# Decoder layers on 8 cores: head weights prepared at other points and in two banks, and sums, queries and keys moved within the units

**Trace summary.** How to read it: one execution, slowest core, us unless ns; L and a number is a source line. 1 busy time by engine, 2 the same in 40 slices (tenths; PEclk the granted TensorE clock), 3 DMA queues, 4 the chain that set the end, 5 groups by cost and what they waited for, 6 DMA issues and landing times.

```text
span 549.0 us, 10074 instructions; the slowest of 8 cores (542.9 to 549.0 us)
## 1 busy us (share of the span) xinstructions
PE 497.3 (91%) x3854; PEld 358.1 (65%) x3854; DVE 337.5 (61%) x634; ACT 228.8 (42%) x631; POOL 265.8 (48%) x251
## 2 busy tenths in 40 slices
PE   3989898997999899879979999999999999999996
PEld 3856566876767677756546567765567656655685
DVE  0476766567247667766675668566774776666133
ACT  1623442126235565315555533455343464444300
POOL 8154520142474320107876857358464286577501
PEclk9999999999779999989999999999999999999999
DMA  7950000012112222700000000000000000000000
GB/s 201 293 137 1 2 1 1 1 34 69 35 35 71 71 84 71 242 1 0 1 1 2 2 1 1 1 4 6 2 1 1 0 9 1 0 2 1 2 1 15
DMA packets 13010, 19.27 MB, mean 35 GB/s; under 512 B 2367, under 2 KB 9232, under 8 KB 12834
## 3 DMA queue, kind: packets, MB, share of 16 engines
q1 hardware_dynamic: 12962, 18.62, 11.9%
HBM read 18.20 MB, written 0.41 MB: 34 GB/s over the span
## 4 chain that ended last, share of the span: by engine, by line
PE 69%; DVE 18%; ACT 6%; issue 3%; DMA 1%; POOL 1%; SPq 0%; POOLq 0%; DVEq 0%; ACTq 0%
PE psum L590 66%; DVE pmax L1376 4%; DVE drec L1386 2%; PE psum L679 2%; ACT probsT L957 1%; ACT prob_ring L957 1%; DMA a_bo<-in_L_attn_bo 1%; DVE xf_tok L1168 1%; PE psum L793 1%; DVE attn L1168 1%; DVE q_hm L1370 1%; DVE kblock L1323 1%; PE psum L628 1%; DVE stat L1160 1%; PE psum L769 1%
## 5 line engine op out<-in xcount | busy, mean ns | idle before, releaser
L957 ACT ACTIVATE prob_ring<-psum 120x400 f32<-120x400 f32 (+2 forms) x224 | 100.3, 467 | 136.1 <-PE psum L590 133.9
L1521 POOL TENSOR_TENSOR scores<-scores,prob_ring 120x800 f32<-120x800 f32 x63 | 118.5, 1880 | 37.7 <-ACT prob_ring L957 32.9
L1376 DVE TENSOR_REDUCE pmax<-psum 100x2 f32<-100x960 f32 (+1 forms) x96 | 106.9, 1154 | 15.5 <-PE psum L590 15.2
L590 PE MATMUL psum<-prob_ring,ctx_tok 120*64 120x200 f32 (+1 forms) x768 | 76.4, 342 | 0.0
L590 PE MATMUL psum<-q_hl,hid 128*120 128x400 f16 (+1 forms) x192 | 67.8, 353 | 5.2 <-ACT prob_ring L957 5.0
L590 PE MATMUL psum<-hid,q_hl 128*100 128x480 f16 (+1 forms) x192 | 56.4, 375 | 14.2 <-DVE pmax L1376 11.4
L590 PEld LDWEIGHTS psum<-prob_ring,ctx_tok 120*64 120x64 f32 (+1 forms) x768 | 51.4, 138 | 21.6 <-issue 9.5
L590 PEld LDWEIGHTS psum<-q_hl,hid 128*120 128x120 f16 (+1 forms) x192 | 25.2, 131 | 36.8 <-ACT prob_ring L957 21.8
L590 PE MATMUL psum<-q_hm,kblock 65*121 65x400 f16 (+1 forms) x144 | 48.0, 334 | 0.0
L1444 POOL TENSOR_TENSOR kblock<-expq,rows_sb 128x400 f16<-128x400 f16 x32 | 26.5, 853 | 40.6 <-PE psum L590 28.2
L1521 POOL TENSOR_TENSOR scores<-prob_ring 121x800 f32<-121x800 f32 x16 | 30.1, 1883 | 31.0 <-ACT prob_ring L957 30.6
(11 more groups left out here) (186 smaller groups left out, 903.8 us busy)
## 6 DMA issues: line engine op xcount, KB each, us to landing
prob_ring<-in_head_w SPq DMA_DIRECT2D x16, 288.0 KB, 2.8
f_W<-in_L_ffn_W SPq DMA_DIRECT2D x2, 1024.0 KB, 11.1
prob_ring<-in_head_w SPq DMA_DIRECT2D x16, 96.0 KB, 2.8
ctx_tok<-in_ctx SPq DMA_DIRECT2D x4, 360.0 KB
a_weights<-in_a_weights SPq DMA_DIRECT2D x1, 1024.0 KB
prob_ring<-in_head_w SPq DMA_DIRECT2D x16, 64.0 KB, 2.9
f_W<-in_L_ffn_w_gate SPq DMA_DIRECT2D x1, 1024.0 KB, 8.0
a_weights<-in_L_ffn_w_up SPq DMA_DIRECT2D x1, 1024.0 KB, 10.0
```

What stands on the lines that cost most here:

```text
L590: return nc.tensor.matmul(out, lhsT, rhs, start=start, stop=stop)
L957: return nc.scalar.activation(out, in_, func, **kw)
L1376: V.tensor_reduce(pmax[:, 2 * heads:2 * heads + 2, piece:piece + 1], w[0:T, :, 0:chunk_at((piece + 1) * CPIECE) - chunk_at(piece * CPIECE) ...
L1521: G.tensor_tensor(psums[0:K, :, :], old[0:K, :, :], prob[g % 4][0:K, :, :], ALU.add)\
```

**Starting point.**

- median of 3 runs: 566.31 us (553.98 to 606.21)
- the profiled execution's own time: 550.82 us
- its span on the slowest core (the cores: 542.9 to 549.0): 549.0 us
- TensorE busy: 497.3 us, 91%
- VectorE busy: 337.5 us, 61%
- GpSimd busy: 265.8 us, 48%
- ScalarE busy: 228.8 us, 42%
- chain that ended last: TensorE 69%, VectorE 18%, ScalarE 6%

**Computes.**

```python
x = _layernorm(x + _L0_attn_ref(x, ...))
x = _layernorm(x + _L0_xattn_ref(x, ctx_512, ...))
x = _layernorm(x + _L0_ffn_ref(x, W1, W2))
x = _layernorm(x + _L1_attn_ref(x, w_norm, w_qkv, w_out))        # the rounds "a1"
x = _layernorm(x + _L1_xattn_ref(x, ctx_512, ...))               # the units
x = _layernorm(x + _L1_ffn_ref(x, w_gate, w_up, w_down))

# x: (32, 100, 256), ctx_512: (32, 1444, 64)
def _L1_xattn_ref(hidden_q, kv_c, Wq, w_kc_q, w_kc_kv, W_qr, W_kr, Wo):
    q_hk = (hidden_q @ Wq.T).reshape(b, s, H, K)                 # H 16, K 128
    q_big = jnp.einsum('bshk,hkq->bshq', q_hk, w_kc_q)           # q 192
    kv_rope = kv_c * cos[None] + _rotate_half(kv_c) * sin[None]
    q_r = jnp.einsum('bshq,hqr->bhsr', q_big, W_qr)              # r 64
    k_r = jnp.einsum('bld,hdr->bhlr', kv_rope, W_kr)
    scores = jnp.einsum('bhsr,bhlr->bhsl', q_r, k_r)
    attn = jax.nn.softmax(scores, axis=-1)
    ctx_c = jnp.einsum('bhsl,bld->bhsd', attn, kv_rope)
    ctx_lat = jnp.einsum('bhsd,hkd->bshk', ctx_c, w_kc_kv)
    return ctx_lat.reshape(b, s, H * K) @ Wo.T
```

**Modification.** The 48 preparing steps get a new order, in which the steps of two heads alternate, and new points: the first 32 stand between the third norm and the second self attention's first scores, behind stages of all four slots, the other 16 in the rounds. Even heads use bank 1, odd heads bank 3, where before every head used both, and a head waits for the head before the last to be stored, not for the last. The numbers of fillers are cut. In the units the sums move from step 1 to step 3, the query from the last step to the one before it, the output and the feed-forward one step later, the keys from steps 1, 2, 3 to 2, 4, 5, the row of ones to its own item, and at step 0 the maximum stands ahead of both chunks. The first query takes bank 0.

```diff
--- before.py
+++ after.py
@@ -349,14 +349,24 @@
         ROTATE_STEPS = range(6, 30, 3)
 
         ROUND_AT = "hid_b"
-        PREP_FROM = "ln3"
-        PREP_TO = "out_a1"
-        PREP_SLOTS = (1, 3)
-        prep_points = [(stage, j) for stage, j in front_order() if j in PREP_SLOTS
-                       and FRONT.index(PREP_FROM) <= FRONT.index(stage) < FRONT.index(PREP_TO)]
-        PREPARE = {prep_points[n * len(prep_points) // (3 * HX)]: n for n in range(3 * HX)}
-        assert len(PREPARE) == 3 * HX
-
+
+
+        PREP_ORDER = [(0, 0), (0, 1)] + [step for h in range(HX) for step in ((h + 1, 0), (h, 2), (h + 1, 1)) if step[0] < HX]
+        PREP_DENSE = 32
+
+        def prep_between(first, end, slots):
+            return [(stage, j) for stage, j in front_order() if j in slots
+                    and FRONT.index(first) <= FRONT.index(stage) < FRONT.index(end)]
+
+        def prep_spread(points, steps):
+            return {points[n * len(points) // len(steps)]: step for n, step in enumerate(steps)}
+
+        PREPARE = {**prep_spread(prep_between("ln3", ("a1", 0, "scores"), range(SLOTS)), PREP_ORDER[:PREP_DENSE]),
+                   **prep_spread(prep_between(("a1", 0, "scores"), "out_a1", (1, 3)), PREP_ORDER[PREP_DENSE:])}
+        assert len(PREPARE) == 3 * HX == len(PREP_ORDER)
+
+        def head_bank(h):
+            return psum[:, 1 + 2 * (h % 2), :]
 
         def half_sem(name, j):
 
@@ -382,8 +392,8 @@
 
 
 
-        FILL = {"ln3": 1, "normed": 2, "quant_x": 3, "quant_xT": 1, "qkv1": 1, "rope": 2, "low1": 2, "qT1": 1, "kT1": 1,
-                "kT1_pause": 3, ("a1", 0, "scores"): 2, ("a1", 1, "scores"): 2, "quant_o": 3, "out_a1": 2}
+        FILL = {"normed": 1, "quant_x": 2, "rope": 1, "low1": 1, "kT1_pause": 2, ("a1", 0, "scores"): 2, ("a1", 1, "scores"): 1,
+                "quant_o": 3, "out_a1": 2}
         FILL_TURN, FILL_QUERY, FILL_MAX, FILL_ROW, FILL_CHUNK = 4, 4, 2, 4, 4
         EARLY_KEYS = {(("a1", 2 * n, "values"), SLOTS - 1): n for n in range(NPIECE)}
         EARLY_BANKS = (4,)
@@ -426,6 +436,7 @@
         def maxima_of(U, lo, hi):
             return [("max", U, k) for k in range(lo, hi)]
 
+        KEYS_AT = (2, 4, 5)
         FFN = [("gate", 0), ("up", 0), ("gate", 1), ("up", 1)]
 
         def between(U, p):
@@ -435,16 +446,16 @@
             j, u = divmod(U, UNITS)
             if U + 1 < NU:
                 uses += [maxima_of(U + 1, k, k + 1) for k in range(MAX_AT[p], MAX_AT[p + 1])]
-            if p == 3 and u == 0 and j > 0:
+            if p == 4 and u == 0 and j > 0:
                 uses.append([("out", j - 1, 0)])
-            if u == 1 and j > 0 and p == 0:
+            if u == 1 and j > 0 and p == 1:
                 uses.append([("flip", j - 1, 0)])
-            if u == 1 and 0 < j < SLOTS - 1 and 0 < p <= len(FFN):
-                uses.append([(FFN[p - 1][0], j - 1, FFN[p - 1][1])])
+            if u == 1 and 0 < j < SLOTS - 1 and 1 < p <= 1 + len(FFN):
+                uses.append([(FFN[p - 2][0], j - 1, FFN[p - 2][1])])
             if u == 2 and 0 < j < SLOTS - 1 and p == 1:
                 uses.append([("down", j - 1, 0)])
-            if u == UNITS - 2 and 1 <= p <= NPIECE and j < SLOTS - 1:
-                uses.append([("keys", j + 1, p - 1)])
+            if u == UNITS - 2 and p in KEYS_AT and j < SLOTS - 1:
+                uses.append([("keys", j + 1, KEYS_AT.index(p))])
             if p == 0 and u == UNITS - 2 and j + 1 < SLOTS:
                 uses.append([("turn", j + 1, 0)])
             return uses
@@ -464,19 +475,22 @@
             if p < PAIRS - 1:
                 first, second, rest = uses[0] if uses else [], uses[1] if len(uses) > 1 else [], \
                     [use for group in uses[2:] for use in group]
-                items = chunks[:1] + first + chunks[1:] + second + pairs
-                items += [("sums", U - 1, 0)] if p == 1 and U >= 1 else []
-                items += rest + late
+                items = first + chunks + second if p == 0 else chunks[:1] + first + chunks[1:] + second + pairs
+                items += [("sums", U - 1, 0)] if p == 3 and U >= 1 else []
+                items += rest
+                items += [("query", U + 2, 0)] if p == PAIRS - 2 and U + 2 < NU else []
+                items += late
             else:
                 items = [("row", U + 1, 0)] if U + 1 < NU else []
-                items += [("query", U + 2, 0)] if U + 2 < NU else []
                 items += pairs + chunks[:1] + [("context", U, 0)] + chunks[1:] + everything + late
+            if (u, p) == (UNITS - 1, 0) and j < SLOTS - 1:
+                items.append(("ones", j + 1, 0))
             if j > 0 and (u, p) in NORM_AT and (j < SLOTS - 1 or u == 0):
                 items.append((NORM_AT[u, p], j - 1, 0))
             return items
 
 
-        NORM_AT = {(0, 3): "ln5", (0, 4): "ln5_end", (2, 1): "final", (2, 3): "final_end"}
+        NORM_AT = {(0, 4): "ln5", (0, 5): "ln5_end", (2, 1): "final", (2, 3): "final_end"}
 
         def opening():
 
@@ -519,7 +533,11 @@
         switch = ITEMS.index(("front_end", SLOTS - 1, 0))
         before, last_in, bank_of, first_use = {}, {}, {}, {}
         held = None
+        FIRST_QUERY = ("query", 0, 0)
+        before[FIRST_QUERY], first_use[FIRST_QUERY], bank_of[FIRST_QUERY] = [], [], SCORE[:1]
         for at, item in enumerate(ITEMS):
+            if item == FIRST_QUERY:
+                continue
             if item in numbers and item not in bank_of or item[0] == "out_begin":
                 free = [b for b in WORK if b != held and (at > switch or b not in LATE_BANKS)]
                 banks = [(b, b + 1) for b in free if b + 1 in free] if item[0] == "max" else [(b,) for b in free]
@@ -598,28 +616,30 @@
                 for _ in range(2 * n):
                     mm(psum[:, ACC, 0:2 * P], ident_b[:], filler)
 
-            def prepare_head(n):
-
-                h, third = divmod(n, 3)
+            def prepare_head(h, third):
+
                 i = h % 2
                 at = h % 2 * LAT
+                bank = head_bank(h)
                 if third == 0:
                     pe.wait_ge(sem(f"head_weights{i}"), 16 * 3 * (h // 2 + 1))
-                    if h >= 1:
-                        pe.wait_ge(sem("head_stored"), h)
+                    if h == 1:
+                        pe.wait_ge(sem("wscale"), 1)
+                    if h >= 2:
+                        pe.wait_ge(sem("head_stored"), h - 1)
                     for c in range(2):
-                        last = mm(psum[0:QH, 1, c * LAT:(c + 1) * LAT], qrT_h[i][:, c * QH:(c + 1) * QH], krT_h[i])
+                        last = mm(bank[0:QH, c * LAT:(c + 1) * LAT], qrT_h[i][:, c * QH:(c + 1) * QH], krT_h[i])
                     last.then_inc(sem("qrkr"), 1)
                 elif third == 1:
-                    mm(psum[at:at + LAT, 3, 0:D], kckv_h[i], woT_h[i])
                     pe.wait_ge(sem("qrkr_sb"), h + 1)
+                    mm(bank[at:at + LAT, 3 * LAT:3 * LAT + D], kckv_h[i], woT_h[i])
                     for c in range(2):
-                        last = mm(psum[0:KX, 1, 2 * LAT:3 * LAT], kcqT_h[i][:, c, :], qrkr[i][:, c, :], c == 0, c == 1)
+                        last = mm(bank[0:KX, 2 * LAT:3 * LAT], kcqT_h[i][:, c, :], qrkr[i][:, c, :], c == 0, c == 1)
                     last.then_inc(sem("cqk"), 1)
                 else:
                     pe.wait_ge(sem("cqk_sb"), h + 1)
                     for c in range(DC):
-                        last = mm(psum[:, 3, D + c * LAT:D + (c + 1) * LAT], wq_h[i][:, c * P:(c + 1) * P], cqk[i])
+                        last = mm(bank[:, c * LAT:(c + 1) * LAT], wq_h[i][:, c * P:(c + 1) * P], cqk[i])
                     last.then_inc(sem("head_weights_used"), 1)
 
             def flip(out, src, dtype=F32):
@@ -945,7 +965,7 @@
                 front(j, stage)
                 fill(FILL.get(stage, 0))
                 if (stage, j) in PREPARE:
-                    prepare_head(PREPARE[stage, j])
+                    prepare_head(*PREPARE[stage, j])
                 if (stage, j) in EARLY_KEYS:
                     early_keys(EARLY_KEYS[stage, j])
             pe.wait_ge(sem("head_stored"), HX)
@@ -963,23 +983,23 @@
                 act.wait_ge(sem("wabs_qkv"), 1)
                 run(wtmp[:, :, 0:D], w_out[:], ACT.Abs, accum_out=wstat[:, 1:2]).then_inc(sem("wabs"), 1)
 
-            def prepare_head(n):
-
-                h, third = divmod(n, 3)
+            def prepare_head(h, third):
+
                 i = h % 2
                 at = h % 2 * LAT
+                bank = head_bank(h)
                 if third == 0:
                     act.wait_ge(sem("qrkr"), h + 1)
-                    run(qrkr[i].rearrange("p c d -> p (c d)"), psum[0:QH, 1, 0:2 * LAT]).then_inc(sem("qrkr_sb"), 1)
+                    run(qrkr[i].rearrange("p c d -> p (c d)"), bank[0:QH, 0:2 * LAT]).then_inc(sem("qrkr_sb"), 1)
                 elif third == 1:
                     act.wait_ge(sem("cqk"), h + 1)
```

(10 more changed lines are left out.)

**Effect.** The edit cost 3.9% of the run time.

The changed kernel takes 575.27 us (median of 4 runs, 572.71 to 593.64) against 560.14 us for the kernel before (553.54 to 606.21 over 4 runs, with the ones told above). The ratio is 1.0387, with a 95% interval from 1.0345 to 1.0429: 3.9% slower, where 542 us had been forecast. Both medians hold disturbed executions, which this ratio and those of the experiments leave out (the one for the steps at the points of before is left with two executions of five, 558.0 and 559.3 us).

A forecast was written before the change was run, and what follows sets the result against it. TensorE was taken to bound the kernel; from 551 us profiled, 3.5 us less in the front plus 11.5 less in the units minus 5 back gave 10 us less, forecast as 542 us, range 530 to 556.

The forecast's parts named there:

- That stretch so grows by some 3 us: Third norm to first scores: about 19 steps moved in cost 16 us, 88 fillings gone save 13 us.
- The rounds give back 6 us: Second self attention's rounds: lose 16 us of TensorE work, a third to a half of it counted as time, 6 us.
- The cut fillers: Nearly all between third norm and first scores: 88 fillings fewer at 0.15 us each, 13 us less work.
- the strongest way to the other side: Front: TensorE, thinned of fillers, falls to clock 0.50, costing 10 us or more; 558 us; slower by over 2%: 0.11.
- The units were to give 10 us less: Units: 11 to 12 us less waiting for maxima and exponentials, against 5 us back for the attention's output.
- The wait for the maxima: Units: with the sums two steps later, most of TensorE's 11.4 us waiting for VectorE to release a bank should go.
- the one for the exponentials: Units: the maximum ahead of both chunks at a unit's start covers about half of the 5.0 us wait for ScalarE.
- The reciprocal's wait ahead of the output: Units: output right behind the sums waits for reciprocal and product, some 1.7 us, three times, 5 us back.

**Why the prediction was wrong.**

The main cause of the loss: the change packs 32 of the 48 steps that prepare the head weights into the stretch between the third norm and the second self attention, in an order in which a weight buffer is used again with only one step in between. In that stretch TensorE falls to half clock and stays there for most of 65 us. The half-clock time of a core, (1 - its mean granted clock) x 2 x its span, goes from 23 us to 77 us on the slowest core.

Among cores of the same execution, where the program is the same, a microsecond of half clock goes with 0.43 us of span (with a third buffer for the head weights: 548.2 us at 21.9 us of it, 561.4 us at 52.8 us), 0.44 us (the change: 565.0 us at 55.4, 574.6 us at 77.0) and 0.47 us (the steps at their old points: 545.0 us at 18.5, 556.2 us at 42.3). These are pairs of cores from the two ends; straight lines through all eight cores give 0.40, 0.39 and 0.44. So the 54 us more are worth an estimated 21 to 24 us (54 x 0.39 to 54 x 0.44), of a difference of 25.6 us in the span.

The rest is smaller and has both signs. TensorE's waits for loads and other engines, from 105 us to the first query of the second part, are 15.4 us where they were 9.2, and 7.9 us of them are for loads of head weights, for which TensorE had not waited in the kernel before. On the other side stand the 88 fillers that are gone: taken out of the kernel before and nothing else, its slowest core was 1.6 us shorter with 5 us more of half clock.

With the steps alone put back to their old points the loss fell from 3.9% to 0.9%; with a third weight buffer alone it fell to 1.8%; with both it was gone (0.9973 of before, interval 0.9933 to 1.0014).

The Trainium skill, in "TensorE: Matmul & The Clock Gate", section "HAM oscillation — how this bites in real kernels", describes a kernel in which TensorE waits for a load between short bursts of work, falls to the low clock, and starts each burst at it; it prices the penalty at half of the throttled time. The trace of the change agrees: the clock falls during the 2.4 us wait for a load and stays at 0.50 through the bursts, and 0.39 to 0.47 us per us is somewhat below the half that the Trainium skill gives. That case does not cover a run that prepared the heads one after another at the close points (1.0286 of before), in which the clock was 0.50 with TensorE busy 10.00 us of 10 and no load waited for.

Point by point:

- "That stretch so grows by some 3 us": this is the step that failed. I priced the 19 steps that moved in at 0.82 us each, 16 us, and the fillers that went at 0.15 us each, 13 us, both at full clock, and took the difference. Measured from the first step of the head preparation to the first scores, the stretch grew by 25.4 us, from 44.0 us (101.4 to 145.4) to 69.4 us (102.3 to 171.7). The count of steps was right: the preparing matmuls in it went from 56 to 144, about 19 steps more. But they took 36.4 us where they had taken 10.5, so 25.9 us more and not 16. The fillers in it gave back 7.2 us (18.6 to 11.4), since those that stayed ran slower. The other matmuls of the stretch took 2.6 us more and TensorE's idle time 4.1 us more. Its mean clock went from 0.92 to 0.67. Over the whole kernel the same 224 preparing matmuls cost 51.9 us and not 39.4.
- I left the loads out altogether. The steps of a head begin with weights that come by DMA, into two buffers. With a step about every 2.4 us (the 16 heads are stored from 117.3 to 227.2 us) and three steps of the other head in between, as in the kernel before, the 3.7 us from freed buffer to landed load are hidden. With the steps close and only one step between, they lie in the chain: 46% of it is loads and 12% their issue from 118 to 150 us. TensorE's own wait for them is 7.9 us, and with a third buffer, which takes that wait away, the kernel took 1.0179 of before and not 1.0387. The page of before showed the loads (16 of 288, 96 and 64 KB, 2.8 to 2.9 us to landing) and the diff showed the order; the product of the two was not worked out.
- The rounds give back 6 us by the prediction. They did: from the first scores to the last mask 70.7 us before, 65.5 us after, 5.2 us less. Two thirds of the 16 us of work taken out of them was no time there. The 6 us was a guess at a share, so that it came out is in part luck: the clock in the rounds was lower too (0.88 against 0.95).
- The cut fillers were counted as a gain in work, and that was right: alone they gave 0.9900. I named their loss as the strongest way to the other side, with the clock at 0.50 in several stretches of the front and some 10 us. The clock was the right mechanism, the fillers the wrong trigger, and 10 us was less than half of the estimated price (21 to 24 us). With the 88 fillers put back into the changed kernel the clock came up (46 us of half clock instead of 77) and the kernel was no faster (1.0464 of before).
- The units were to give 10 us less. Alone they gave 1.0005 (0.9965 to 1.0046). The wait for the maxima fell only from 11.4 to 5.8 us, the one for the exponentials from 5.0 to 2.8 us. The reciprocal's wait ahead of the output was sized rightly (5 us forecast for three waits, 6.2 us measured for four). The 2.9 us that the moved queries now wait for their copies were not foreseen. The term mis-sized is the maxima's: I took "most of 11.4 us", and half of it went. All of TensorE's waits from 245 us on came to 19.4 us where they had been 18.2.

What stays open: why the clock stays at 0.50 at the close points once no load is waited for. The runs show that it is tied to where the steps stand, and that fillers raise it at their own cost. They do not separate the share of small float32 matmuls from that of the gaps between them. The two banks and the alternating order were not tried by themselves. With the steps at their old points and the third buffer, everything else of the change in place, the kernel took 0.9973 of before; with the cut fillers alone it took 0.9900 (0.9809 to 0.9990). The intervals overlap, so a loss of a point or two by order, banks and units is not excluded.

**What to carry to other kernels.**

Before work is moved closer together, follow what feeds it: take the time from a freed buffer to the landed load (3.7 us here) and count the steps that lie between the two in the new order and at the new spacing, not the old. Price work that is moved into a thin stretch at the clock that this stretch may have, and read off the cores of one execution what a microsecond of half clock costs. Waits that go away in one place of an in-order list come back at the item that now stands right behind its producer, so count both sides before a gain is booked.

**What the runs showed of the hardware.**

- TensorE can be fully busy by the profile and yet be granted half clock for long: 10.00, 9.81 and 10.00 us busy of 10 at a clock of 0.50, in a run of the changed kernel that prepared the heads one after another. The clock had fallen behind a wait of 2.1 us and came back some 38 us later; in the kernel before it came back after 6 to 7 us from falls behind waits of 1.6 and 1.4 us.
- Cores that run the same program on the same kind of data in one execution can differ by 11 to 13 us of 550 with the granted clock: 548.2 us at 0.980 against 561.4 us at 0.953 with a third weight buffer in the changed kernel and at most 0.5 us of waits for head weights on either core.
- Fillers did not pay for themselves in this stretch: 88 more in the changed kernel with a third weight buffer took 12 us of half clock away (52.8 to 40.4 us) and left the time at 1.018 of before; 88 fewer in the kernel before gave 0.990.
- A load of 64 KB behind two others took 3.7 us from the free buffer to use: 0.8 us while SyncE issued the first two, and 2.8 us from the issue of the last to its landing. The Trainium skill, in "DMA: Bandwidth & Descriptors", section "Anatomy of one DMA — SWDGE (gpsimd) path", gives about 2.0 us of fixed cost plus the bytes over the bandwidth for loads issued by GpSimd; these loads are issued by SyncE, and the trace has 2.8 us for them.
